# Two probabilities of a query turned as one 32-bit word; contexts, keys and experts turned by PE

**Trace summary.** How to read it: one execution, slowest core, us unless ns; L and a number is a source line. 1 busy time by engine, 2 the same in 40 slices (tenths; PEclk the granted TensorE clock), 3 DMA queues, 4 the chain that set the end, 5 groups by cost and what they waited for, 6 DMA issues and landing times.

```text
span 3069.9 us, 57365 instructions; the slowest of 8 cores (3034.9 to 3069.9 us)
## 1 busy us (share of the span) xinstructions
PE 2903.3 (95%) x20256; PEld 1597.9 (52%) x20256; DVE 1604.2 (52%) x2295; ACT 1454.9 (47%) x2082; POOL 120.7 (4%) x227
## 2 busy tenths in 40 slices
PE   3999999999979999998999999999999988999999
PEld 2545555555534444444466666656656654444444
DVE  3525666666622220011399999999999993000000
ACT  3416666666621110001188888888888883000000
POOL 0000000000100100000000000000000010000000
PEclk8889999999989999999999999999999999999999
DMA  9524444444398898546212222232222226577652
GB/s 221 136 34 64 70 66 63 64 70 70 54 206 217 212 241 185 131 97 144 52 36 51 37 40 47 37 51 36 38 51 37 43 46 134 127 151 156 143 130 69
DMA packets 162354, 295.97 MB, mean 96 GB/s; under 512 B 89232, under 2 KB 97424, under 8 KB 148880
## 3 DMA queue, kind: packets, MB, share of 16 engines
q0 software_dynamic: 39568, 155.37, 30.9%
q1 hardware_dynamic: 104080, 103.38, 13.0%
q10 hardware_dynamic: 18432, 33.56, 2.9%
HBM read 386.80 MB, written 41.42 MB: 139 GB/s over the span
## 4 chain that ended last, share of the span: by engine, by line
PE 84%; DMA 9%; issue 3%; DVE 2%; ACT 2%; SPq 0%; ACTq 0%; DVEq 0%; POOL 0%; POOLq 0%
PE PS L331 28%; PE PS L441 26%; PE PS L308 8%; PE PS L319 8%; PE PS L401 8%; DMA PP<-x 4%; PE PS L378 4%; DMA QC<-cst 2%; PE PS L366 2%; DVE stats L465 1%; PE PS L345 1%; ACT wqsb L587 1%; DMA wqsb<-xn 1%; DMA xnT<-wo 1%; ACT cst L646 1%
## 5 line engine op out<-in xcount | busy, mean ns | idle before, releaser
L331 PE MATMUL PS<-xnT,wqsb 128*128 128x512 bf16 x4096 | 1009.8, 382 | 9.3 <-ACT QC L635 4.3
L441 PE MATMUL PS<-xnT,QC 128*128 128x512 bf16 x4096 | 916.5, 381 | 18.6 <-PE PS L441 6.4
L542 DVE SCALAR_TENSOR_TENSOR S<-basesb,PS 128x1024 f32<-128x1024 f32 (+7 forms) x768 | 671.8, 902 | 132.8 <-PE PS L401 127.7
L547 DVE TENSOR_REDUCE cols<-S 128x1 f32<-128x128 f32 (+15 forms) x512 | 658.5, 1286 | 90.6 <-DVE S L542 74.8
L662 ACT COPY PP<-PS 128x1024 bf16<-128x1024 bf16 (+7 forms) x768 | 561.4, 766 | 277.2 <-PE PS L319 276.5
L441 PEld LDWEIGHTS PS<-xnT,QC 128*128 128x128 bf16 x4096 | 400.7, 98 | 506.5 <-issue 34.2
L331 PEld LDWEIGHTS PS<-xnT,wqsb 128*128 128x128 bf16 x4096 | 390.8, 98 | 468.3 <-issue 72.4
L672 ACT ACTIVATE PP<-S,cols 128x128 bf16<-128x128 f32 (+15 forms) x512 | 615.2, 1202 | 13.9 <-DVE cols L547 13.7
L563 DVE TENSOR_TENSOR S<-PS,S 128x512 f32<-128x512 f32 x128 | 88.4, 691 | 822.5 <-PE PS L441 794.5
L308 PE MATMUL PS<-V,PP 128*128 128x129 bf16 x4352 | 332.7, 221 | 68.5 <-ACT cst L646 64.6
L308 PEld LDWEIGHTS PS<-V,PP 128*128 128x128 bf16 x4352 | 277.4, 98 | 216.6 <-issue 160.0
(11 more groups left out here) (54 smaller groups left out, 681.4 us busy)
## 6 DMA issues: line engine op xcount, KB each, us to landing
xnT<-wo POOLq DMA_DIRECT2D x144, 512.0 KB, 23.7
wqsb<-wq POOLq DMA_DIRECT2D x64, 1024.0 KB, 10.2
S<-x SPq DMA_DIRECT2D x128, 256.0 KB, 6.7
out<-S ACTq DMA_DIRECT2D x128, 256.0 KB, 6.5
PP<-x SPq DMA_DIRECT2D x12, 2048.0 KB, 19.5
S<-x SPq DMA_DIRECT2D x4, 2048.0 KB, 14.7
QC<-awt POOLq DMA_DIRECT2D x8, 1024.0 KB, 29.2
xn<-wqsb SPq DMA_DIRECT2D x7, 1024.0 KB, 13.3
```

The source lines that it names most:

```text
L331: mm = E.matmul(bank(6).rearrange("p (t n) -> p t n", t=4), wqs[:, h % 2, k, :], xnT[:, tt * 4:(tt + 1) * 4, k, :], start=(k == 0), stop=( ...
L441: mm = E.matmul(bank(OB[g % 64 % 3]), lhs, wo_r[:, gi % WOS, i % 4, :], start=(i == 0), stop=(i == KO - 1))
L542: E.scalar_tensor_tensor(s_ring(c, s)[:, ka:kz], base[:, S - q0 + ka:S - q0 + kz], SLOPES[h], slot(part % 2)[:, 0:kz - ka], ALU.mult, ALU. ...
L547: E.tensor_reduce(c_nm[s % 4], s_ring(c, s)[:, 0:parts[-1][1]], axis=AX.X, op=ALU.max, negate=True).then_inc(v_m, 1)
```

**Timings so far.**

| what | before |
|---|---|
| time, median of 3 runs | 3185.11 us (3065.38 to 3221.69) |
| profiled execution: time | 3071.47 us |
| its span, slowest core (all cores) | 3069.9 us (3034.9 to 3069.9) |
| PE busy | 2903.3 us, 95% |
| PE weight loads busy | 1597.9 us, 52% |
| VectorE busy | 1604.2 us, 52% |
| ScalarE busy | 1454.9 us, 47% |
| granted TensorE clock by core | 0.976 to 0.988 |

**Reference program.**

```python
xn = (x - mean) / sqrt(var + 1e-5)
# attention: 32 heads of 128, causal, with a linear bias by distance
q = (xn @ Wq).reshape(b, s, 32, 128)
k, v = split(xn @ Wkv)                       # 128 each, shared by the heads
scores = einsum('bqhd,bkd->bhqk', q, k) / sqrt(128) + slope[h] * (kpos - qpos)
attn = softmax(where(kpos <= qpos, scores, -inf))
a = einsum('bhqk,bkd->bqhd', attn, v).reshape(b, s, 4096) @ Wo
# experts: the 16 best of 64 by a router of 16 dimensions
r = (xn @ Wq_w.T) @ keys.T
gate = softmax over the top 16 of r, 0 elsewhere
z = (xn @ A_w.T).reshape(b, s, 64, 8) * gate[..., None]
y = z.reshape(b, s, 512) @ B_w.T * 2
out = x + a + y
```

**Patch.** Two bf16 probabilities lie side by side in one 32-bit word: that of a key in the first half of a unit's blocks and that of the key half the unit further on. The exponent reads the scores in two runs and writes them interleaved (`p_halves`, `s_halves`). PE turns 128 words of 128 queries in one transpose of float32 data with a float32 identity, four such blocks to a PSUM bank. ScalarE's copy reads the bank as bf16 and writes the two halves apart. For an odd number of blocks the two halves overlap by one block. Contexts are written in pairs into words too, and PE turns two words for every four units in place of a DMA; keys and gated products are turned by PE in bf16 in place of DMAs. The copies of turned tokens, half of them VectorE's before, are all ScalarE's. The identity matrix is loaded first, the store of the router's matrix comes later, a fourth buffer serves the second half's tokens, and three small tiles of the gate are merged.

```diff
+LX = 5
+def key_words(c, qt):
+    nb = c * 8 + qt + 1
+    return nb, (nb + 1) // 2
+def word_turns(c, qt):
+    m = key_words(c, qt)[1]
+    return [(a, min(a + 4, m)) for a in range(0, m, 4)]
...
+    identw = sb("identw", [128, 128], F32)
...
+    cst = cst_f[:].rearrange("p (b n two) -> p b two n", b=4, two=2)
+    cst_w = cst_f[:].bitcast(F32).rearrange("p (b n) -> p b n", b=4)
...
+    def s_halves(c, s):
+        nb, m = key_words(c, s % NT)
+        return bass.AP(S_f[:].tensor, s % RING[c] * (4096 // RING[c]),
+                       [[4096, 128], [(nb - m) * 128, 2], [1, m * 128]])
+    def p_halves(c, s):
+        m = key_words(c, s % NT)[1]
+        return p_ring(c, s)[:, 0:m * 256].rearrange("p (n two) -> p two n", two=2)
...
 # SyncE
-                    E.dma_start_transpose(out=kT[:, tok * 128:(tok + 1) * 128].rearrange("p (a n) -> p a n", a=1),
-                                          in_=kb[:, n % 2, :]).then_inc(t_k[n % 2], 16)
...
-                    E.dma_start_transpose(out=zgT[:, ORDER[c][i - AL - 2]], in_=zg[:, n % 2, :]).then_inc(t_z[n % 2], 16)
...
-                    E.dma_start_transpose(out=QC[:, t0:t0 + 4, u // NT, :], in_=cst[:, hf % 2, :]).then_inc(t_c[hf % 2], 16)
...
 # GpSimd
+        E.dma_start(out=ident[:], in_=dident).then_inc(l_id, 16)
         E.dma_start(out=keysT[:], in_=dkeyst).then_inc(l_c, 16)
         E.dma_start(out=wqw, in_=dwqw).then_inc(l_wqw, 16)
-        E.dma_start(out=ident[:], in_=dident).then_inc(l_id, 16)
...
 # PE
         def transposes(c, u):
+            words = p_ring(c, u).bitcast(F32)
             E.wait_ge(a_e, c * UN + u + 1)
-            for i, (ka, kz) in enumerate(unit_parts(c, u % NT)):
-                part = PART[(c, u)] + i
-                if part >= 2:
-                    E.wait_ge(a_t, part - 1)
-                for k in range(ka, kz, 128):
-                    mm = E.transpose(tp(part)[:, k - ka:k - ka + 128], p_ring(c, u)[:, k:k + 128], ident[:])
+            for i, (ma, mz) in enumerate(word_turns(c, u % NT)):
+                turn = TURN[(c, "part", u, i)]
+                if turn >= 2:
+                    E.wait_ge(a_t, turn - 1)
+                for m in range(ma, mz):
+                    mm = E.transpose(tp(turn)[:, (m - ma) * 128:(m - ma + 1) * 128],
+                                     words[:, m * 128:(m + 1) * 128], identw[:])
                 mm.then_inc(p_t, 1)
+        def context_transposes(c, hf):
+            turn = TURN[(c, "ctx", hf)]
+            E.wait_ge(a_av, c * UN + 4 * hf + 4)
+            E.wait_ge(a_t, turn - 1)
+            for j in range(2):
+                mm = E.transpose(tp(turn)[:, j * 128:(j + 1) * 128], cst_w[:, (2 * hf + j) % 4, :], identw[:])
+            mm.then_inc(p_t, 1)
...
+        def key_transpose(c, i):
...
+            E.transpose(turned(e)[:, 0:128], kb[:, n % 2, :], ident[:]).then_inc(p_kt, 1)
+        def expert_transposes(c, i):
...
+            for j in range(4):
+                mm = E.transpose(turned(e)[:, j * 128:(j + 1) * 128], zg[:, n % 2, j * 128:(j + 1) * 128], ident[:])
+            mm.then_inc(p_zt, 1)
...
-                query_matmuls(c, (76 if c else 72) + 8 * s, 80 + 8 * s)
+                if c == 0:
+                    query_matmuls(c, 72 + 8 * s, 76 + 8 * s)
+                if s >= LX and (s - LX) % 4 == 3:
+                    context_transposes(c, (s - LX) // 4)
+                query_matmuls(c, 76 + 8 * s, 80 + 8 * s)
                 if s >= LAG[c]:
                     values(c, s - LAG[c])
                 if s >= LT:
                     transposes(c, s - LT)
...
 # ScalarE
+            def context_out(hf):
+                h, half = divmod(hf, 2)
+                turn = TURN[(c, "ctx", hf)]
+                E.wait_ge(p_t, turn + 1)
+                E.copy(QC[:, half * 4:half * 4 + 4, h, :].rearrange("p (x two) n -> p x two n", two=2),
+                       tp(turn)[:, 0:256].bitcast(BF16).rearrange("p (x n two) -> p x two n", n=128, two=2)).then_inc(a_t, 1)
...
-                        E.copy(pt_ring(c, u)[:, ka // 128:kz // 128, :],
-                               tp(part)[:, 0:kz - ka].rearrange("p (j n) -> p j n", n=128)).then_inc(a_t, 1)
+                        out = pt_ring(c, u)[:, 0:m * 256].rearrange("p (two n) -> p two n", two=2)
+                        E.copy(out[:, :, ma * 128:mz * 128],
+                               tp(turn)[:, 0:(mz - ma) * 128].bitcast(BF16).rearrange("p (n two) -> p two n", two=2)).then_inc(a_t, 1)
...
-                L = c * 1024 + (qt + 1) * 128
-                E.activation(p_ring(c, s)[:, 0:L], s_ring(c, s)[:, 0:L], AF.Exp, bias=c_nm[s % 4]).then_inc(a_e, 1)
+                E.activation(p_halves(c, s), s_halves(c, s), AF.Exp, bias=c_nm[s % 4]).then_inc(a_e, 1)
```

More of the change, by code:

```diff
@@ L125, in bank, with tp, turned @@
         return PS[:, i * 512:(i + 1) * 512]
-    def tp(part):
-        return bank(4 + part % 2).bitcast(BF16)
+    def tp(turn):
+        return bank(4 + turn % 2)
+    def turned(e):
+        return bank(2 + e % 4).bitcast(BF16)
     def slot(i):
@@ L152, in build_program @@
     l_r = sems("l_r", 4)
-    l_xn = sems("l_xn", 3)
-    t_k, t_z = sems("t_k", 2), sems("t_z", 2)
-    t_c = sems("t_c", 2)
+    l_xn = sems("l_xn", 4)
     st_wr, st_xn, st_o = sem("st_wr"), sems("st_xn", 2), sems("st_o", 4)
[L160 to L164, removed]
+    p_wr, p_x, p_kt, p_zt, p_kv, p_z, p_q, p_s, p_t, p_av, p_wo, p_o = (sem(n) for n in (
+        "p_wr", "p_x", "p_kt", "p_zt", "p_kv", "p_z", "p_q", "p_s", "p_t", "p_av", "p_wo", "p_o"))
+    v_set, v_wr, v_st, v_ln, v_g, v_z, v_b, v_m, v_rz, v_o = (sem(n) for n in (
+        "v_set", "v_wr", "v_st", "v_ln", "v_g", "v_z", "v_b", "v_m", "v_rz", "v_o"))
     a_wr, a_ln, a_xn, a_x, a_k, a_v, a_s, a_ge, a_q, a_e, a_t, a_av = (sem(n) for n in (
@@ L176, in build_program @@
         PART[(c, UN)] = n
+    TURN = {}
+    n = 0
+    for c in range(NC):
+        for s in range(UN + LX + 4):
+            if s >= LX and (s - LX) % 4 == 3 and s - LX < UN:
+                TURN[(c, "ctx", (s - LX) // 4)] = n
+                n += 1
+            if 0 <= s - LT < UN:
+                for i in range(len(word_turns(c, (s - LT) % NT))):
+                    TURN[(c, "part", s - LT, i)] = n
+                    n += 1
+                TURN[(c, "unit", s - LT)] = n
+    TILE = {}
+    n = 0
+    for c in range(NC):
+        for i in range(EARLY if c else 1):
+            TILE[(c, "x", i)] = n
+            n += 4
+        for i in range(NT + AL + 2):
+            if 0 <= i - 1 < NT:
+                TILE[(c, "k", i - 1)] = n
+                n += 1
+            if (EARLY if c else 1) <= i + 1 < NT:
+                TILE[(c, "x", i + 1)] = n
+                n += 4
+            if 0 <= i - AL - 1 < NT:
+                TILE[(c, "z", i - AL - 1)] = n
+                n += 1
+        TILE[(c, "end")] = n
     def xn_src(c, i):
@@ L197, in p_sync @@
                     E.dma_start(out=xb[t], in_=dx[t * 128:(t + 1) * 128, :]).then_inc(l_x[t], 16)
-                E.wait_ge(a_wr, 1)
-                E.dma_start(out=dwr, in_=wrt).then_inc(st_wr, 16)
-            for i in range(NT + AL + 2):
+            for i in range(NT):
                 if c == 0 and i + 2 < NT:
@@ L204, in p_sync @@
                 if c == 0 and i + 2 == NT:
+                    E.dma_start(out=identw[:], in_=dident).then_inc(l_idw, 16)
+                    E.wait_ge(a_wr, 1)
+                    E.dma_start(out=dwr, in_=wrt).then_inc(st_wr, 16)
                     E.dma_start(out=base[:], in_=dbase).then_inc(l_base, 16)
-                if c and EARLY <= i < NT:
+                if c and 4 <= i < NT:
                     load_xn(i)
[L208 to L211, removed]
-                    E.dma_start_transpose(out=kT[:, tok * 128:(tok + 1) * 128].rearrange("p (a n) -> p a n", a=1),
-                                          in_=kb[:, n % 2, :]).then_inc(t_k[n % 2], 16)
-                if i >= AL + 2:
-                    n = n0 + i - AL - 2
-                    E.wait_ge(v_z, n + 1)
-                    E.dma_start_transpose(out=zgT[:, ORDER[c][i - AL - 2]], in_=zg[:, n % 2, :]).then_inc(t_z[n % 2], 16)
[L218 to L223, removed]
-                    E.dma_start_transpose(out=QC[:, t0:t0 + 4, u // NT, :], in_=cst[:, hf % 2, :]).then_inc(t_c[hf % 2], 16)
             E.wait_ge(p_av, (c + 1) * UN)
@@ L273, in p_pool @@
             for h in range(H):
-                if c and h == 0:
-                    E.wait_ge(st_xn[0], 16 * 4)
-                if h == 1:
+                if h == 1 or c and h == 0:
                     E.wait_ge(p_x, 4 * NT * (c + 1))
@@ L285, in p_pool @@
                 if j >= WOS:
-                    E.wait_ge(p_wo, gi - WOS + 1)
+                    fo, qo = divmod(gi - WOS, WOG)
+                    if qo < WOG - 1:
+                        E.wait_ge(p_wo, fo * (WOG - 1) + qo + 1)
+                    else:
+                        E.wait_ge(p_o, (fo + 1) * NT)
```

(100 more changed lines are left out.)

69 lines of the change are left out of this document (34 added, 35 removed).

**Predicted.** PE was taken to set the end, with VectorE and ScalarE close behind in the second half's attention. Savings of 21, 40 and about 10 us, less 4.5, were summed as 71: 3071 to 3000 us, 8 in 10 between 2935 and 3130.

**Outcome.** New time over old: 1.0242, so slower.

| what | before | after |
|---|---|---|
| time, median of four runs each | 3125.61 us (3065.38 to 3221.69) | 3508.05 us (3394.19 to 3615.04) |
| time, the two runs of each that the ratio takes | 3065.38 and 3066.11 us | 3137.59 and 3142.02 us |
| ratio of those runs | | 1.0242, 95% interval 1.0198 to 1.0286 |
| span of core 0 in the traces | 3044.3 us | 3124.6 us |
| its granted clock | 0.986 | 0.989 |

The kernel became slower by 2.4%.

The account below looks back on a forecast made before the run.

Parts of the forecast that it names:

- The context turns and the transposing DMAs: Each half: 128 context turns reduce the saving; transposing DMAs no longer waited for give, with the identity wait, about 10 us.
- If a word costs what a bf16 block costs: PE, both attentions: at a bf16 block's price per word it loses 21 and 79 us, 40 of the latter taken.
- ScalarE's work: Second half's attention: ScalarE gains about 50 us (4% more elements, 52 context copies), to about 765, beside VectorE's 764.
- The wait for the identity matrix: The 20.1 us wait for the identity matrix, together with the transposing DMAs, was to give about 10 us.
- The sum: Whole kernel: 71 us less, from 3071 to 3000, with 4.5 us charged for 80 turns of keys and experts.
- The other side: PE turns each word in four passes, 224 ns; 2560 turns take 573 us, kernel about 3380; slower by over 2%: 0.26.

**Why the prediction was wrong.**

I predicted 3000 us, 8 times in 10 between 2935 and 3130; it took 3137.59 and 3142.02. The main cause is the turning of the contexts on PE. With that alone put back to the DMA the kernel took 1.0006 of the time before (0.9986 to 1.0027), where the whole change took 1.0242 (1.0198 to 1.0286): about 72 us. With the probabilities put back to bf16 blocks as well it took 0.9929 (0.9911 to 0.9947), so the words cost 0.8%, some 24 us more, and by these ratios what is left of the change gains 0.7%, 22 us.

That last gain is one of the granted TensorE clock, and not shown to come from the change. On the chip of these runs, in the ten runs of the kernel before with no core under 0.975, 54 of 80 cores were granted 0.976 to 0.980 and took 3062 us in median, the other 26 at least 0.985 and 3036. With contexts and probabilities put back all 32 cores had at least 0.985 and took 3035. So among cores of like clock the change costs 92 us (3127 against 3036): 70 for the contexts (3127 against 3058), 23 for the words (3058 against 3035), and nothing for the rest. Where such cores lose their time is seen in the one trace of before: four cores were at 0.81 from 100 to 150 us and began the attention 19 us after the others. Nor is it a matter of the start's edits alone: on another chip every core of the kernel before had 0.985 or more, while two cores of the kernel with the probabilities alone put back, which keeps the changed start, were at 0.81 there.

How the context turns cost that much, on core 0 (3124.6 us with them, 3052.5 without): in the first half's attention, which PE bounds (655 of 672 us busy), 18 us, of which 17 are PE's own work (64 turns of two words, 0.25 us each by the timeline, make 16). In the second half's attention 50 us: 24 of PE's work and 26 of its waits. The context turn holds one of the two PSUM banks of the ring of turns until ScalarE has copied it, and that copy stands behind an exponent of up to 2.6 us; PE stopped 62 times, 75 us in all, in the middle of a unit. Without the context turns these 75 us were gone, but some 49 came back as waits for ScalarE at the contexts' scaling and at the queries.

That the wait comes from the ring is read from the timelines. The run that took the context turns out removed the bank's hold, PE's turns and 36 us of ScalarE's work in that stage (1047 to 1011) at once, so no run gives the bank's share by itself. ScalarE's 36 us are less than the stage's 50, and the wait does not come with ScalarE's load: with exponent, turn and copy of the probabilities back in plain bf16, ScalarE was busy 86% of the stage and PE still waited 69 us; without the context turns that stage, on another chip, was another 36 us shorter (1033.3 against 1069.0).

Point by point:

- *The context turns and the transposing DMAs.* I priced the former at 7 us in each half (128 turns at 56 ns), and wrote of the latter as of DMAs "that nobody waits for any more", worth part of 10 us. This is the step that failed worst: 14 us forecast, some 70 measured. I counted the turns as work on PE, at half their price, and did not ask which buffer they share and who frees it. The contexts' DMAs cost nearly nothing before: on core 0 ScalarE waited 9.3 us for them and PE 2.9 in the whole span.
- *If a word costs what a bf16 block costs.* On this I had PE gain 21 us in the first half's attention and 40 in the second's. A word costs 110 ns, double a block's 56, so PE gained nothing: 2304 words at 110 are 253 us, 4352 blocks at 56 were 244. I named 112 ns as a price at which the saving is gone, and that came true. The Trainium skill ("TensorE: Matmul & The Clock Gate", "Terms") has a transpose mode that is four times faster for FP32; it gives no price beside bf16, and that the turn would so stay near the bf16 one was my inference, which the 110 ns against 56 refute. Whether that mode was at work here no run shows. But the price alone did not decide: with a short turn at the forecast 56 ns the two attention stages fell by 17 and 16 us only, and the kernel still took 1.0213 (1.0173 to 1.0254), because in the second half PE waited for what it had saved.
- *ScalarE's work.* I had the exponent grow by 4% for the padded blocks. It grew by 33% in mean (1200 to 1592 ns), since writing every second bf16 goes at 1.12 ns an element instead of 0.82 (between 1024 and 2048 elements: 2596 - 1448 ns against 1991 - 1147, by 1024). ScalarE came to 95% of the second half's attention, where I had 92%. With the exponent written plainly, and the rest left, that stage fell by 28 us; without the context turns the words cost 20 us there (1053.4 against 1033.3), with ScalarE at 96% against 85% and PE's work the same (980 and 979 us). So this is the second cause; a plain write without the context turns was not run.
- *The wait for the identity matrix.* It became a wait of 20.1 us for the next load of the queue; the start gained 2.7 us on core 0.
- *The sum.* Its terms, 21, 40 and 10 less 4.5, give 66.5 and not 71; the slip is small beside the rest.
- *The other side.* I gave 0.26 to slower by over 2%, for four passes on PE and 3380 us (the terms named there give 3400). A word took 110 ns and not the 224 of four passes; that slower came at all was by another way, and no merit of that rival.

Open is what holds the clock of some cores at 0.81 at the start, and how much of the 50 us in the second half's attention is the bank's. A context turn with a PSUM bank of its own was not measured: all eight banks are in use.

**What to carry to other kernels.**

Work moved onto an engine brings its buffers with it: before adding a turn to a ring of two banks, ask which instruction frees the bank, and what stands ahead of that instruction in its engine's queue. A transfer that is hardly waited for (12 us of 3044 here) can stay where it is. When data is packed to halve one engine's instructions, price the packing on the engine that writes it, per element and by form, and look for that engine's share in the stage where it is highest. When the metric is the slowest core, compare cores of like clock before a gain or a loss of under 1% is put down to an edit: here 26 us lay between cores of the same kernel at 0.976 to 0.980 and at 0.985 or more.

**What the hardware showed that I had not expected.**

- PE's turn of a 128x128 block of float32 takes 110 ns in a run of them, a bf16 block 56, both at a granted clock of 1.00; the weight loads show 142 ns in mean for float32 and 98 for bf16. Whether the load or the turn makes the difference no run tells apart. The Trainium skill ("TensorE: Matmul & The Clock Gate", "Weight-path perf modes — Fast Weight Load (FWL) and DoubleRow") has the fast load on only for types other than FP32, with which the two means agree.
- Cores of one kernel and one run can differ by some 20 us with the clock that they are granted in the first 250 us: four cores at 0.81 from 100 to 150 us took 3056 to 3070 us, the four at 1.00 there 3035 to 3044, with PE busy in both (50.00 us of 50 on core 5, 47.91 on core 0).
- ScalarE's bf16 write to SBUF with a step of two elements takes 1.12 ns an element instead of 0.82, and the scaling of 128 elements 418 ns instead of 374; its bf16 read from PSUM with the same step costs nothing (1010 against 1012 ns for 1024). Reading the scores in two runs costs next to nothing (2003 ns for 2048 elements, 1991 in one run).
